# The last attention of a chain of four decoder blocks: maxima inside the scores' matmul, and outputs and softmax sums in one matmul

## The chip, the core and the metric

The kernel runs on one core of a Trainium2 chip. The metric is the time of one execution on the device in microseconds (us), and the median of several runs is quoted. The core's engines are TensorE (PE in the profile; its weight loads are PEld), VectorE (DVE), ScalarE (ACT), GpSimd (POOL) and SyncE (SP), which issues the DMAs.

## The reference

The reference runs four transformer blocks in a row on x (8 x 512 x 256), with cross attention to a context of the same shape. The first three blocks hold five attentions of 16 heads of 16 dimensions, and MLPs; the kernel runs them as stages 0 to 4, and nothing in them is changed. The change is in the last block, which has 16 heads of 64 dimensions, no scale, and no mask:

```python
def _L3_xattn_ref(hidden_states, key_value_states, wq, wk, wv, wo, norm_w):
    var = jnp.mean(jnp.square(hidden_states), axis=-1, keepdims=True)
    normed = hidden_states * jax.lax.rsqrt(var + EPS) * norm_w
    ...
    q = split_heads(normed @ wq)            # (8, 16, 512, 64)
    k = split_heads(key_value_states @ wk)
    v = split_heads(key_value_states @ wv)
    scores = jnp.einsum('bhqd,bhkd->bhqk', q, k)
    attn = jax.nn.softmax(scores.astype(jnp.float32), axis=-1).astype(scores.dtype)
    ctx = jnp.einsum('bhqk,bhkd->bhqd', attn, v)
    ctx = ctx.transpose(0, 2, 1, 3).reshape(b, q_len, N_HEADS * D_KV)
    return hidden_states + ctx @ wo
```

## The kernel before

The last stage is written out by hand for each engine, in functions whose names begin with `tail_`. It walks over 64 pairs of heads: n is the pair, b = n // 8 its batch of 512 tokens, m = n % 8 its place in the batch, and j (0 or 1) the head in the pair. Head 0 of a pair lies in partitions 0 to 63 and head 1 in 64 to 127, for q, k and the outputs alike. Each pair takes four steps, kt = 0 to 3, one for each tile of 128 keys; there are 256 steps. A "batch" below always means one b.

In a step TensorE does the following, in this order.

- `tail_exp_scores` (L908, L911) makes the scores of 128 keys against 512 queries for both heads, keys in partitions. L908 multiplies K by Q in float32, with a contraction over 64 rows for each head, into `psT[0]` and `psT[1]`. L911 adds the negative maximum of each query: `pick_max` has ones in one row of each half, and the bf16 row `mrows` holds the negative maxima, so that a matmul over 64 rows adds that row to all keys.
- `tail_max_scores` (L895) makes bf16 scores the other way round, queries in partitions, for the step five ahead. VectorE reduces them (`tail_maximum`, L1343) to the negative maxima, in columns 0 and 64 of `nmb`.
- `tail_fill` makes whatever the list `tail_extras` names for this step. It uses two PSUM buffers in turn (`small` and `psT[3]`). The kinds are: q and k (projections for two pairs ahead, kt 0 and kt 1, L635), s (the softmax sums of the pair before, kt 2, L877), m (transposes that bring the maxima of the next pair into rows, kt 3, L880), v (a V tile of 128 tokens and 8 heads for the next batch, L873, in kt 2 and kt 3 of m = 3 to 6), x (transposes of the normalised x of the next batch, L630), and y (the output projection of 128 tokens of the batch before, L642, in kt 2 and kt 3 of m = 1 and 2).
- `tail_outputs` (L923) multiplies V (64 columns a head) by the probabilities of the step before, in float32. Both heads write one buffer, head 0 into partitions 0 to 63 and head 1 into 64 to 127. There are two such buffers, `psO5 = [psO, psT[2]]`, used by pairs in turn.

ScalarE takes the exponentials of both heads in one instruction (L1081, 1024 columns) and copies q, k, m, x and half of V out of PSUM (`tail_take`). VectorE reduces the maxima, copies the other half of V, adds y to x, and for each pair takes the reciprocal of the sums (L1334) and multiplies the outputs by it (L1338). GpSimd adds the four tiles of probabilities of a pair (`tail_sum`, L1460); the fill s then sums them over the partitions with ones as weights (`onesf`), so that each of 64 rows of a head holds the sum. In float32, one matmul shows as two instructions in the trace.

Of the kernel before, what the change touches and what calls it, by code (L numbers as in the profile page):

```python
# [7 lines left out]
B = 8  # L8
# [147 lines left out]
def tail_extras(n, kt):  # L156
# [13 lines left out]
    if kt >= 2 and m in (1, 2) and b:  # L170
        names.append(f"y{b - 1}_{2 * m + kt - 4}")
    if kt >= 2 and 3 <= m < 7 and b + 1 < B:
        names.append(f"v{b + 1}_{2 * m + kt - 8}")
# [3 lines left out]
TAIL_FIRST = [f"x0_{c}" for c in range(C)] + ["q0", "k0", "q1", "k1"] + [f"v0_{i}" for i in range(2 * T)] + ["m0"]  # L177
TAIL_END = [f"s{PAIRS - 1}"] + [f"y{B - 1}_{t}" for t in range(T)]
# [111 lines left out]
def build(nc, x, ctx, ctxT, maskB, maskBT, maskS, maskST, vecs, wa, wm1, wm2, w5, eye, tri, triT, out):  # L290
    with ExitStack() as stack:
# [38 lines left out]
        tail_summed = semaphore("tail_summed")  # L330
# [62 lines left out]
        parts = sb("parts", [P, 8 * S + P], BF16)  # L393
        low5 = sb("low5", [P, 2, 8 * S])
# [22 lines left out]
        onesf = sb("onesf", [P, DL])  # L417
# [5 lines left out]
        Qf = low5[:, 0].rearrange("p (u a c n) -> p u a c n", u=2, a=2, c=C)  # L423
        Kf = low5[:, 1].rearrange("p (u a c n) -> p u a c n", u=2, a=2, c=C)
# [16 lines left out]
        V5 = [low5[:, i].rearrange("p (t n) -> p t n", t=T) for i in range(2)]  # L441
        o5 = [out5[:, i].rearrange("p (m n) -> p m n", m=NP) for i in range(2)]
        P5 = [probs[:].rearrange("p a j n -> p (a j) n")[:, 2 * i:2 * i + 2, :] for i in range(T)]
        pacc = [oN[:, 2 * i:2 * i + 2, :] for i in range(2)]
        V_flat = V[:].rearrange("p a t h d -> p (a t h d)")
        Q5 = [V_flat[:, i * S:(i + 1) * S] for i in range(3)]
        K5 = [V_flat[:, i * S:(i + 1) * S] for i in range(3, 6)]
        qb5 = [parts[:, i * S:(i + 1) * S] for i in range(2)]
        kb5 = [parts[:, i * S:(i + 1) * S] for i in range(2, 4)]
        mrows = [parts[:, i * S:(i + 1) * S] for i in range(4, 6)]  # L450
        nmb_flat = parts[:, 6 * S:8 * S]
        nmb = [nmb_flat[:, i * S:(i + 1) * S].rearrange("p (t n) -> p t n", t=T) for i in range(2)]
        pick_max = parts[:, 8 * S:8 * S + P]
# [4 lines left out]
        wo = Wo[:, 0:C * D].rearrange("p (c n) -> p c n", c=C)  # L458

# [167 lines left out]
        def _(pe):  # L627
# [215 lines left out]
            def tail_fill(name):  # L843
# [13 lines left out]
                if kind == "s":  # L857
                    pe.wait_ge(tail_summed, 3 * i + 3)
# [16 lines left out]
                elif kind == "s":  # L875
                    for j in range(2):
                        last = nc.tensor.matmul(dst[DL * j:DL * (j + 1), :], onesf[:], pacc[i % 2][:, j, :], start=True, stop=True)  # L877
# [7 lines left out]
            def tail_max_scores(at):  # L885
# [7 lines left out]
                for j in range(2):  # L893
                    rows = slice(DL * j, DL * (j + 1))
                    last = nc.tensor.matmul(psS[j], qb5[n % 2][rows, qt * P:(qt + 1) * P], kb5[n % 2][rows, :], start=True, stop=True)  # L895
                last.then_inc(tail_s_full, 1)

            def tail_exp_scores(at):
# [7 lines left out]
                for j in range(2):  # L906
                    rows = slice(DL * j, DL * (j + 1))
                    nc.tensor.matmul(psT[j], K5[n % 3][rows, kt * P:(kt + 1) * P], Q5[n % 3][rows, :], start=True, stop=False)  # L908
                for j in range(2):
                    rows = slice(DL * j, DL * (j + 1))  # L910
                    last = nc.tensor.matmul(psT[j], pick_max[rows, :], mrows[n % 2][rows, :], start=False, stop=True)  # L911
                last.then_inc(tail_st_full, 1)

            def tail_outputs(at):
# [3 lines left out]
                if kt == 0 and n >= 2:  # L918

                    pe.wait_ge(tail_o_scaled, n - 1)  # L920
                for j in range(2):
                    h = 2 * m + j
                    last = nc.tensor.matmul(psO5[n % 2][DL * j:DL * (j + 1), :], V5[b % 2][:, kt, h * DL:(h + 1) * DL],  # L923
                                            P5[kt][:, j, :], start=kt == 0, stop=kt == T - 1)
# [4 lines left out]
            pe.wait_ge(tail_set, 2)  # L929
# [5 lines left out]
            for i in range(2 * T):  # L935
                name = f"v0_{i}"
                pe.wait_ge(tail_small_read[tail_bank(name)], tail_fills(name) + 2)
# [621 lines left out]
```

## Time and profile before

| | before |
|---|---|
| median of 3 runs | 5233.54 us (5226.03 to 5235.08) |
| profiled execution | 5238.51 us |
| its span in the trace | 5236.7 us |
| TensorE matmul busy | 4648.7 us (89%) |
| VectorE, ScalarE, GpSimd busy | 3017.8, 2310.5, 963.7 us |
| first and last exponential of the last stage | 4023.0 and 5207.3 us |

Times in the rows are counted from the start of the span. The profiled execution is 2 us longer than its span and 5 us above the median. Busy time of matmuls counts an overlap of matmuls once and contains the way of the data through the array, so the distance between the starts of two groups is the better measure of what a group occupies. A "x4" in the timeline means four instructions merged into a line.

### The profile page before, as it was taken

The numbers are of one execution on the slowest core, as the hardware profiler recorded it, in microseconds if no ns is written. First come the engines' busy times: TensorE is split into PE (matmuls) and PEld (weight loads), VectorE is DVE, ScalarE is ACT, GpSimd is POOL, SyncE is SP. The second block draws the span as 40 slices with busy tenths as digits, with TensorE's granted clock in tenths as the row PEclk, the third lists the DMA queues.
The fourth block names the chain that finished last, engine by engine and source line by source line (L and its number), as shares of the span: only waits on it lengthen the run. The fifth ranks groups of instructions, "written<-read, shape, count | busy, mean of one in ns | idle before, by whom it ended". The sixth has DMA issues, their size and how long they took to land.

```text
span 5236.7 us, 70053 instructions
## 1 busy us (share of the span) xinstructions
PE 4648.7 (89%) x24484; PEld 1877.5 (36%) x24484; DVE 3017.8 (58%) x6690; ACT 2310.5 (44%) x3011; POOL 963.7 (18%) x831
## 2 busy tenths in 40 slices
PE   5898898888887989999888888888877999999999
PEld 2333333333332333343444433333333333333333
DVE  5766676556667767666455665445422545554554
ACT  3444454456664444434444444443432433333332
POOL 0111111101110111111111111110111433333333
PEclk9999999999999999999999999999988999999999
DMA  1111111121111100001111211110111000000000
GB/s 55 35 42 56 38 48 42 35 73 65 56 65 48 37 35 31 30 29 51 62 59 57 68 56 45 39 35 33 43 36 52 1 13 13 13 13 13 1 13 9
DMA packets 152323, 201.92 MB, mean 39 GB/s; under 512 B 18993, under 2 KB 102321, under 8 KB 150706
## 3 DMA queue, kind: packets, MB, share of 16 engines
q1 hardware_dynamic: 151986, 197.31, 11.2%
q8 instruction: 226, 3.70, 0.3%
q14 instruction: 111, 0.91, 0.1%
HBM read 128.86 MB, written 68.42 MB: 38 GB/s over the span
## 4 chain that ended last, share of the span: by engine, by line
PE 64%; DVE 14%; issue 12%; ACT 4%; DMA 4%; POOL 1%; SPq 1%; DVEq 0%; ACTq 0%; POOLq 0%
PE psO L707 7%; PE small L635 7%; PE psT L764 6%; PE small L642 6%; PE psS L663 6%; PE psT L682 5%; PE psT L908 4%; DVE out L1141 3%; PE psT L773 3%; PE small L773 3%; DVE nmb L1144 3%; PE psT L635 2%; PE psT L873 2%; PE psO L923 2%; PE psT L642 2%
## 5 line engine op out<-in xcount | busy, mean ns | idle before, releaser
L966 ACT ACTIVATE probs<-psT 128x1024 f32<-128x1024 f32 (+3 forms) x1280 | 1160.9, 961 | 1054.1 <-PE psT L682 858.4
L1144 DVE TENSOR_REDUCE nmb<-psS 128x2 bf16<-128x1024 f32 x512 | 627.8, 1226 | 332.7 <-PE psS L663 331.9
L682 PE MATMUL psT<-low 32*128 32x512 f32 (+3 forms) x5120 | 771.7, 621 | 49.7 <-ACT probs L966 28.2
L1141 DVE CUSTOM_DVE_ANT_0 out<-psS,pens_sb 128x512 f32<-128x512 f32 x1024 | 665.4, 687 | 81.4 <-issue 60.0
L663 PE MATMUL psS<-out 32*128 32x512 bf16 (+3 forms) x2560 | 494.1, 383 | 219.1 <-DVE nmb L1141 121.4
L707 PE MATMUL psO<-probs,V 128*32 128x512 f32 (+3 forms) x5120 | 673.6, 600 | 1.2 <-ACT probs L966 1.0
L1343 DVE TENSOR_REDUCE parts<-psS 128x2 bf16<-128x1024 f32 x256 | 314.9, 1230 | 522.0 <-PE psS L895 522.0
L1081 ACT ACTIVATE probs<-psT 128x1024 f32<-128x1024 f32 x256 | 262.2, 1024 | 526.0 <-PE psT L911 526.0
L663 PEld LDWEIGHTS psS<-out 32*128 32x128 bf16 x2560 | 121.1, 91 | 900.7 <-DVE nmb L1141 367.5
L764 PE MATMUL psT<-out,W 128*128 128x512 f32 x768 | 378.8, 618 | 0.5
L1460 POOL TENSOR_TENSOR oN<-oN,probs 128x1024 f32<-128x1024 f32 x128 | 300.7, 2349 | 316.1 <-ACT probs L1081 315.8
L996 ACT ACTIVATE low<-small,vec 128x256 f32<-128x256 f32 (+1 forms) x464 | 262.2, 617 | 204.2 <-PE small L635 204.2
L1154 DVE TENSOR_TENSOR probs<-probs,parts 128x1024 f32<-128x1024 f32 x256 | 315.5, 1232 | 59.8 <-ACT probs L966 51.4
L682 PEld LDWEIGHTS psT<-low 32*128 32x128 f32 x5120 | 252.2, 192 | 145.8 <-issue 77.7
L1409 POOL TENSOR_TENSOR var<-mhalf 128x4 f32<-128x4 f32 x80 | 17.0, 212 | 1527.3 <-ACT low L996 1527.3
L908 PE MATMUL psT<-V 64*128 64x512 f32 x1024 | 290.0, 643 | 2.2 <-ACT parts L1071 1.0
L1016 ACT ACTIVATE gel<-psT,vec 128x512 f32<-128x512 f32 x192 | 131.9, 687 | 323.9 <-PE psT L764 323.9
L1141 DVE CUSTOM_DVE_ANT_0 out<-psS,tri_row 128x384 f32<-128x384 f32 (+3 forms) x512 | 230.8, 487 | 58.9 <-issue 50.6
L635 PE MATMUL small<-hT,Wqkv 128*128 128x256 f32 (+1 forms) x656 | 242.9, 494 | 24.2 <-DVE low L1178 18.7
L642 PE MATMUL small<-Wo,oN 128*128 128x256 f32 x640 | 188.5, 435 | 81.8 <-POOL oN L1416 48.9
L1138 DVE MEMSET scratch<- 128x1 f32 x768 | 45.3, 59 | 357.8 <-PE psS L663 357.5
L1460 POOL TENSOR_TENSOR oN<-probs 128x1024 f32<-128x1024 f32 x64 | 150.5, 2351 | 422.7 <-ACT probs L1081 422.7
(163 smaller groups left out, 5822.6 us busy)
## 6 DMA issues: line engine op xcount, KB each, us to landing
o_mid<-out SPq DMA_DIRECT2D x160, 256.0 KB, 2.0
oN<-o_mid SPq DMA_DIRECT2D x160, 128.0 KB
oN<-r_mid SPq DMA_DIRECT2D x80, 256.0 KB
x_mid<-xe SPq DMA_DIRECT2D x40, 512.0 KB, 3.0
xw<-x_mid SPq DMA_DIRECT2D x36, 512.0 KB, 4.0
xe<-x_mid SPq DMA_DIRECT2D x36, 512.0 KB, 4.8
cT<-ctxT SPq DMA_DIRECT2D x20, 512.0 KB, 7.3
W<-wm SPq DMA_DIRECT2D x6, 1024.0 KB, 8.0
```

Source lines behind the costliest of these rows:

```text
L635: last = nc.tensor.matmul(dst[:, tokens], w[:, c, cols], src[:, c, tokens], start=c == 0, stop=c == C - 1)
L642: last = nc.tensor.matmul(dst[:, i * D:(i + 1) * D], src[:, c, t * P:(t + 1) * P], w[:, c, :], start=c == 0, stop=c == n - 1)
L663: last = nc.tensor.matmul(psS[e][:, 0:n], Qb[rows_of(j), q, a, c, qt * P:(qt + 1) * P], Kb[rows_of(j), q, c, 0:n], start=True, stop=True)
L682: last = nc.tensor.matmul(psT[j][:, q0:S], Kf[rows_of(j), q, a, c, kt * P:(kt + 1) * P], Qf[rows_of(j), q, a, c, q0:S], start=True, stop=p ...
L707: last = nc.tensor.matmul(psO[32 * j:32 * j + 32, q0:S], V[:, u.parity, kt, head(g, j), :], probs[:, i % 2, j, q0:S], start=kt == 0, stop= ...
L764: last = nc.tensor.matmul(psT[m % 2], W1[:, c, m * P:(m + 1) * P], hM[:, c, :], start=c == 0, stop=c == C - 1)
L908: nc.tensor.matmul(psT[j], K5[n % 3][rows, kt * P:(kt + 1) * P], Q5[n % 3][rows, :], start=True, stop=False)
L966: nc.scalar.activation(probs[:, i % 2, two, q0:S], psT_all[:, two, q0:S], ACT.Exp, scale=float(DH) ** -0.5)\
L1141: nc.vector.tensor_tensor_reduce(junk[:, e, 0:n], psS[e][:, 0:n], penalty, 1.0, -3.0e38, ALU.add, ALU.max, nmb4[:, g, qt, at:at + 1]).then ...
L1144: nc.vector.tensor_reduce(nmb4[:, g, qt, row:row + 33:32], psS_both[:, :, 0:n], AX, ALU.max)\
L1154: nc.vector.tensor_tensor(two, two, both, ALU.min).then_inc(sem["limited"], 1)
L1460: nc.gpsimd.tensor_tensor(pacc[n % 2], before, P5[kt], ALU.add).then_inc(tail_summed, 1)
```

## The change

Each head gets tiles of K and Q of its own with 128 rows. The other head's 64 rows of the K tile are zero except for one row of ones, and the same rows of the Q tile hold the negative maxima (the transposed row and zeros). One float32 matmul over 128 rows then gives scores less maxima, and `pick_max`, `mrows` and L911 go. V gets, between the 64 columns of each two heads, 64 columns of ones; a matmul of 128 columns then gives the outputs of a head in one half of the partitions and its sums in the other half. GpSimd's additions and the fill s go. Each head now has a PSUM buffer (`psO5[j]`), so there is only one set for all pairs. After a pair's last outputs VectorE copies the outputs and ScalarE the sums to SBUF; reciprocal and product work from there, in kt 2. V has one buffer of both halves of heads and not two; its fills come once a pair in kt 2, the even ones (first four pairs of heads) half a batch ahead, the odd ones in the batch itself. y moves to kt 3 of m = 1, 2 and 3 (the last with two), x to kt 3 of m = 5. New copies come for q, k and m, since each head has its own tile.

```diff
-    if kt == 1 and m == 5 and b + 1 < B:
+    if kt == 3 and m == 5 and b + 1 < B:
         names += [f"x{b + 1}_{c}" for c in range(C)]
-    if kt == 2 and n:
-        names.append(f"s{n - 1}")
...
+    if kt == 3 and 1 <= m < T and b:
+        names += [f"y{b - 1}_{t}" for t in ((0,), (1,), (2, 3))[m - 1]]
+    if kt == 2 and m < T:
+        names.append(f"v{b}_{2 * m + 1}")
+    if kt == 2 and m >= T and b + 1 < B:
+        names.append(f"v{b + 1}_{2 * (m - T)}")
...
-TAIL_FIRST = [...] + ["q0", "k0", "q1", "k1"] + [f"v0_{i}" for i in range(2 * T)] + ["m0"]
+TAIL_FIRST = [...] + ["q0", "k0", "q1", "k1"] + [f"v0_{2 * t}" for t in range(T)] + ["m0"]
...
+        def with_ones(kt, h):
+            return V5[:, kt, h // 2, DL * (h % 2):DL * (h % 2 + 2)]
+        def pairs5(kt, half):
+            at = V5[:, kt, 4 * half:4 * half + 4, :].rearrange("p m (a n) -> p m a n", a=3)
+            return at[:, :, 0:3:2, :]
...   tail_max_scores
-                    last = nc.tensor.matmul(psS[j], qb5[n % 2][rows, qt * P:(qt + 1) * P], kb5[n % 2][rows, :], ...)
+                    last = nc.tensor.matmul(psS[1 - j], qb5[n % 2][rows, qt * P:(qt + 1) * P], kb5[n % 2][rows, :], ...)
...   tail_exp_scores
-                    nc.tensor.matmul(psT[j], K5[n % 3][rows, kt * P:(kt + 1) * P], Q5[n % 3][rows, :], start=True, stop=False)
-                for j in range(2):
-                    rows = slice(DL * j, DL * (j + 1))
-                    last = nc.tensor.matmul(psT[j], pick_max[rows, :], mrows[n % 2][rows, :], start=False, stop=True)
+                    last = nc.tensor.matmul(psT[j], K5[n % 3][j][:, kt * P:(kt + 1) * P], Q5[n % 3][j], start=True, stop=True)
...   tail_outputs
-                if kt == 0 and n >= 2:
-                    pe.wait_ge(tail_o_scaled, n - 1)
+                if kt == 0 and n:
+                    pe.wait_ge(tail_o_out, n)
+                    pe.wait_ge(tail_sums_out, n)
...
-                    last = nc.tensor.matmul(psO5[n % 2][DL * j:DL * (j + 1), :], V5[b % 2][:, kt, h * DL:(h + 1) * DL],
-                                            P5[kt][:, j, :], start=kt == 0, stop=kt == T - 1)
+                    last = nc.tensor.matmul(psO5[j], with_ones(kt, 2 * m + j), P5[kt][:, j, :], start=kt == 0, stop=kt == T - 1)
...   ScalarE, tail_take
-                    nc.scalar.activation(Q5[i % 3], src[:], ACT.Copy)
+                    for j in range(2):
+                        nc.scalar.activation(Q5[i % 3][j][rows5(j)], src[rows5(j)], ACT.Copy)
                     last = nc.scalar.activation(qb5[i % 2], src[:], ACT.Copy)
...   (k likewise)
-                    last = nc.scalar.activation(mrows[i % 2], src[:], ACT.Copy)
+                    for j in range(2):
+                        last = nc.scalar.activation(Q5[i % 3][j][rows5(1 - j)], src[rows5(1 - j)], ACT.Copy)
...   ScalarE, new; called in kt 0, behind the fills' copies
+            def tail_sums(n):
+                act.wait_ge(tail_pv_done, T * (n + 1))
+                if n >= 2:
+                    act.wait_ge(tail_recip, n - 1)
+                for j in range(2):
+                    last = nc.scalar.activation(o_sum[n % 2][rows5(j)], psO5[j][rows5(1 - j)], ACT.Copy)
+                last.then_inc(tail_sums_out, 1)
...   VectorE, new; the first called in kt 1 ahead of the reduction, the second in kt 2 behind the fills
+            def tail_take_outputs(n):
+                dve.wait_ge(tail_pv_done, T * (n + 1))
+                if n >= 2:
+                    dve.wait_ge(tail_o_scaled, n - 1)
+                for j in range(2):
+                    last = nc.vector.tensor_copy(o_raw[n % 2][rows5(j)], psO5[j][rows5(j)])
+                last.then_inc(tail_o_out, 1)
+
+            def tail_scale(n):
+                b, m = divmod(n, NP)
+                dve.wait_ge(tail_sums_out, n + 1)
+                if n:
+                    dve.wait_ge(tail_o_scaled, n)
+                nc.vector.reciprocal(vtmp[:], o_sum[n % 2]).then_inc(tail_recip, 1)
+                dve.wait_ge(tail_recip, n + 1)
+                dve.wait_ge(tail_o_out, n + 1)
+                nc.vector.tensor_tensor(o5[b % 2][:, m, :], o_raw[n % 2], vtmp[:], ALU.mult).then_inc(tail_o_scaled, 1)
...   VectorE, before the stage
-            nc.vector.memset(pick_max, 0.0).then_inc(tail_set, 1)
+            nc.vector.memset(V5[:, :, :, DL:2 * DL], 1.0).then_inc(tail_set, 1)
+            for i in range(3):
+                for j in range(2):
+                    last = nc.vector.memset(K5[i][j][rows5(1 - j)], 0.0)
...
+                    last = nc.vector.memset(K5[i][j][DL * (1 - j):DL * (1 - j) + 1], 1.0)
...   VectorE, moments and normalising of the next batch's x
-                if m == 4 and kt == 2 and b + 1 < B:
+                if m == 5 and kt == 2 and b + 1 < B:
                     tail_normalise(b + 1)
...   GpSimd: tail_sum is gone
```

## Rows read from the trace of the kernel before

**Rows 1.** Windows view, one stretch: length; PE, PEld, DVE, ACT, POOL busy; clock; DMA.
```profile
4171.00:4319.00 148.00, 146.36 (x597) 53.17 (x594) 75.59 (x69) 54.96 (x75) 55.48 (x27) 1.00 0.03 11
```
**Rows 2.** Source view of L1081: shortest, median, longest ns; first and last start.
```profile
L1081 ACT ACTIVATE probs<-psT x256: 1024/1024/1027, 4023.0 to 5207.3; 128x1024 f32<-128x1024 f32 x128
```
**Rows 3.** Timeline of PE: a kt 2 and a kt 3 with V, then kt 0.
```profile
4228.66 1.13 PE L908 MATMUL psT<-V 64*128 64x512 f32 x4
4229.62 0.38 PE L911 MATMUL psT<-parts 64*128 64x512 bf16 x2
4229.84 0.38 PE L895 MATMUL psS<-parts 64*128 64x512 bf16 x2
4230.15 1.08 PE L877 MATMUL small<-oN,onesf 128*64 128x512 f32 x4
4231.16 1.98 PE L873 MATMUL psT<-pens_sb,cT 128*128 128x512 f32 x4
4233.07 1.08 PE L923 MATMUL psT<-probs,low 128*64 128x512 f32 x4
4234.08 1.13 PE L908 MATMUL psT<-V 64*128 64x512 f32 x4
...
4235.58 0.40 PE L880 MATMUL small<-identb,parts 128*128 128x128 bf16 x4
4235.81 1.94 PE L873 MATMUL psT<-pens_sb,cT 128*128 128x512 f32 x4
...
4238.69 1.13 PE L908 MATMUL psT<-V 64*128 64x512 f32 x4
...
4243.10 1.13 PE L908 MATMUL psT<-V 64*128 64x512 f32 x4
```
**Rows 4.** Timeline, the stage's prologue: fills back to back, then L895.
```profile
4007.65 1.88 PE L873 MATMUL small<-pens_sb,cT 128*128 128x512 f32 x4
...
4009.37 1.88 PE L873 MATMUL psT<-pens_sb,cT 128*128 128x512 f32 x4
...
4011.18 0.39 PE L895 MATMUL psS<-parts 64*128 64x512 bf16 x2
```
**Rows 5.** Timeline: kt 2 and kt 3 without V, and the step behind them.
```profile
4612.55 1.13 PE L908 MATMUL psT<-V 64*128 64x512 f32 x4
...
4615.91 1.13 PE L908 MATMUL psT<-V 64*128 64x512 f32 x4
...
4618.21 0.59 ACT L1071 ACTIVATE parts<-psT 128x512 bf16<-128x512 f32 x1
...
4618.85 1.13 PE L908 MATMUL psT<-V 64*128 64x512 f32 x4
...
4620.56 0.39 PE L895 MATMUL psS<-parts 64*128 64x512 bf16 x2 [0.36 <-DVE parts L1343]
```
**Rows 6.** Timeline of PE: a y, what follows it, the same y a batch later.
```profile
4186.51 3.72 PE L642 MATMUL psT<-gel,out 128*128 128x256 f32 x16
4190.16 1.08 PE L923 MATMUL psT<-probs,low 128*64 128x512 f32 x4
...
4339.80 1.56 PE L642 MATMUL psT<-gel,out 128*128 128x256 f32 x6
```
**Rows 7.** Timeline before the stage: VectorE's memset and normalising, TensorE's start.
```profile
3969.49 0.48 DVE L1358 MEMSET parts<- 128x512 uint32 x1 [3.12 <-DMA x_mid<-xe]
...
3977.11 1.14 DVE L1123 TENSOR_SCALAR xn<-xw,rstd 128x256 f32<-128x256 f32 x4 [1.98 <-POOL rstd L1447]
...
3985.22 1.11 PE L630 MATMUL small<-ident,xn 128*128 128x128 f32 x4 [19.57 <-DMA gel<-w]
```
**Rows 8.** Lines view from 4000 us on, by form: busy us, mean ns, idle before.
```profile
L1343 DVE TENSOR_REDUCE parts<-psS 128x2 bf16<-128x1024 f32 x256 | 314.9, 1230 | 522.0 <-PE psS L895 522.0
...
L1334 DVE RECIPROCAL vtmp<-small 128x512 f32<-128x512 f32 x63 | 210.8, 3347 | 6.8 <-PE small L877 6.8
...
L1325 DVE COPY low<-psT 128x512 f32<-128x512 f32 x32 | 22.1, 692 | 50.1 <-PE psT L873 49.2
```

More of the change, by code:

```diff
@@ L329, in build @@
         tail_pv_done = semaphore("tail_pv_done")
-        tail_summed = semaphore("tail_summed")
+        tail_o_out = semaphore("tail_o_out")
+        tail_sums_out = semaphore("tail_sums_out")
+        tail_recip = semaphore("tail_recip")
         tail_o_scaled = semaphore("tail_o_scaled")
@@ L893, in tail_max_scores @@
                 for j in range(2):
-                    rows = slice(DL * j, DL * (j + 1))
-                    last = nc.tensor.matmul(psS[j], qb5[n % 2][rows, qt * P:(qt + 1) * P], kb5[n % 2][rows, :], start=True, stop=True)
+                    rows = rows5(j)
+                    last = nc.tensor.matmul(psS[1 - j], qb5[n % 2][rows, qt * P:(qt + 1) * P], kb5[n % 2][rows, :], start=True, stop=True)
                 last.then_inc(tail_s_full, 1)
@@ L934, in _ @@
             tail_fill(TAIL_FIRST[-1])
-            for i in range(2 * T):
-                name = f"v0_{i}"
+            for t in range(T):
+                name = f"v0_{2 * t}"
                 pe.wait_ge(tail_small_read[tail_bank(name)], tail_fills(name) + 2)
@@ L945, in _ @@
                 if at:
-                    if at % (T * NP) == 1:
-                        for i in range(2 * T):
-                            name = f"v{n // NP}_{i}"
+                    if at > 1 and at % (T * T) == 1:
+                        half = at // (T * T) % 2
+                        for t in range(T):
+                            name = f"v{n // NP}_{2 * t + half}"
                             pe.wait_ge(tail_small_read[tail_bank(name)], tail_fills(name) + 2)
@@ L1054, in tail_take @@
                 i, part = (int(k) for k in (name[1:] + "_0").split("_")[:2])
-                if kind in "sy" or (kind == "v" and part % 2):
+                if kind == "y" or (kind == "v" and part % 2):
                     return
@@ L1085, in _ @@
             for at in range(T * PAIRS):
+                n, kt = divmod(at, T)
                 tail_exponentials(at)
-                for name in tail_extras(*divmod(at, T)):
+                for name in tail_extras(n, kt):
                     tail_take(name)
+                if kt == 0 and n:
+                    tail_sums(n - 1)
+            tail_sums(PAIRS - 1)
         @block.vector
@@ L1318, in tail_take @@
                 i, part = (int(k) for k in (name[1:] + "_0").split("_")[:2])
-                if kind not in "svy" or (kind == "v" and part % 2 == 0):
+                if kind not in "vy" or (kind == "v" and part % 2 == 0):
                     return
@@ L1372, in _ @@
                 b, m = divmod(n, NP)
+                if kt == 1 and n:
+                    tail_take_outputs(n - 1)
                 if at + T + 1 < T * PAIRS:
@@ L1469, in _ @@
             tail_rsqrt(0)
-            for n in range(PAIRS):
-                b, m = divmod(n, NP)
-                for kt in range(1, T):
-                    if m == 4 and kt == 1 and b + 1 < B:
-                        tail_rsqrt(b + 1)
-                    tail_sum(n, kt)
+            for b in range(1, B):
+                tail_rsqrt(b)
 def in_chunks(w):
```

87 lines of the change are left out of this document (34 added, 53 removed).

## The prediction

> **What bounds the kernel now.** The change touches only the last stage (the T5 attention), so I read that stage alone. First the windows view: in 148 us of this stage TensorE (the first busy figure) is busy for 146.4, VectorE for 75.6, ScalarE for 55.0 and GpSimd for 55.5, at a granted clock of 1.00 [rows 1]. So TensorE sets the time, the three other engines have room, and there is no clock to win back. The line of the exponentials gives the length: 256 steps of one key tile for one pair of heads, the first at 4023.0 and the last at 5207.3, so 1184 us for 255 steps, 4.64 us each [rows 2].
>
> Busy time of matmuls overlaps, so I did not cost anything by it. I went to the timeline of TensorE and took the distance from the start of one group to the start of the next; this is what a group really occupies. Reading it so, a step without fill is: scores for the exponentials at L908 and the rows of maxima at L911, 1.18 us together up to L895; the scores for the maxima at L895, 0.31; the outputs at L923, 1.01 [rows 3]. A fill stands between L895 and L923. The important thing to see is how little the packed groups cost. L908 holds four instructions (a float32 matmul is recorded as two), the two heads in different halves of the rows; from its start to that of L911 it takes 0.96 us. L923 has the two heads in different halves of the columns and also four instructions: 1.01 us. A fill of four instructions that use the full array takes 1.91 between other shapes [rows 3]. In the prologue such fills stand behind each other with nothing between: 1.72 from one to the next, 0.43 an instruction [rows 4]. So two instructions of the two halves run side by side, and four take the time of two. There are row pairs and column pairs, and this stage lives on both.
>
> The steps of a pair of heads are then (kt is the key tile): kt 0 and kt 1, with the fill of q or k, 4.41 each [rows 3]; kt 2 with the sums at L877 and a fill of V, 5.42; kt 3 with the maxima's transposes at L880 and a fill of V, 4.61; 18.85 in all [rows 3]. Without V fills kt 2 is 3.36 and kt 3 is 2.94, and in kt 0 of the next pair L895 starts 1.71 and not 1.18 after L908, because TensorE waits for VectorE's reduction L1343, which is late behind the reciprocal [rows 5]: 8.82 + 3.36 + 2.94 + 0.53 = 15.65 in all. A projection y between them takes 3.65 [rows 6]; two of these with a pair make 22.4. A batch has four pairs with V, two with y and two with neither: 75.4 + 44.8 + 31.3 = 151.5, and the x transposes some 1.9. The distance of the first y of two batches is 153.29 [rows 6], so the reading of the steps holds within 0.1.
>
> **The change part by part.**
>
> *Scores in 128 rows.* Two float32 matmuls per step that are packed by rows (0.96) and two bf16 ones (about 0.22; together 1.18) give way to two float32 matmuls in the full array. By the fills back to back that is 1.72 [rows 4]. From such a group to L895 (64 rows, bf16) it is 1.81 [rows 4], so 0.09 for the change of shape. New: 1.81 against 1.18, +0.63 a step.
>
> *Outputs and sums in one matmul of 128 columns.* The column pair (1.01) becomes two full matmuls, 1.72: no shape changes before the next scores, which are full too. +0.71 a step. A fill between L895 and the outputs no longer has a change of shape behind it: 1.72 and not 1.91, -0.19 where there is one.
>
> *The sums at L877 are gone*, with the ones of L877's weights. That is 3.36 less 2.50 (a bare step, 1.18 + 0.31 + 1.01), 0.86, or 1.01 where a fill follows [rows 3, 5]. GpSimd's additions go too; nobody but the sums and the probability buffers waited for them, so they are worth nothing of their own.
>
> New steps: a bare one is 1.81 + 0.31 + 1.72 = 3.84. With a q, k or V fill 5.56. The change puts one V fill into kt 2 of each pair, and y into kt 3. kt 3 has the transposes of the maxima, 0.23 [rows 3], so 4.07. There the next scores also wait for two copies of the maxima and not one. The exponential can start when the scores' group ends (busy time 1.98 for such a group), ends 1.02 later at 3.0, and two copies of 0.59 [rows 5] end at 4.2 if nothing overlaps, at about 4.08 if each starts a tenth before the end of the one before, as they now do. I take 4.08 and keep 4.25 as the upper bound.
>
> *VectorE and ScalarE.* Added per pair on ScalarE: one more copy each for q, k and the maxima, two for the sums, 5 x 0.59 = 3.0; on VectorE two copies of 0.69 (a copy of that size out of PSUM takes this at L1325) [rows 8]. By busy time ScalarE goes from 55 of 148 to about 79 of 178, VectorE from 76 to about 87 of 178. Both stay under half. The stall of 0.53 comes about where the steps behind the reciprocal are short: reciprocal and product (3.35 and 0.69) and the two reductions beside them (1.23 each) are 6.5 us of VectorE's queue, against 3.36 + 2.94 = 6.3 of TensorE's steps kt 2 and kt 3. The new steps give it 9.6, so this stall goes away.
>
> *One output buffer.* With psO and psT[2] holding one head each, the first outputs of a pair (in kt 1) wait until the last outputs of the pair before (end of kt 0) are copied out by both engines. What is queued behind them is all of TensorE. From the end of kt 0 TensorE has 3.84 us of scores, maxima and k fill; the copies take about 0.15 to start and 1.2 on ScalarE (q's copies are over by then) and 1.4 on VectorE, whose queue has them ahead of the next reduction. They are done 2.3 us early, so this costs nothing; if the cover were gone, each us of lateness would cost 64.
>
> *x a step group later.* The normalised x for the next batch is now made in kt 2 of m = 5, behind the reciprocal and product, 1.14 long [rows 7], and its transposes come in kt 3. VectorE: reduction (1.23) until 3.5 after the start of kt 2, scaling until 7.5, normalising until 8.7. TensorE reaches the transposes at 5.56 + 2.12 = 7.7. A wait of 1.0, and about 0.3 for the maxima behind it: 1.2 in each of seven batches.
>
> *A batch.* 8 x (3 x 5.56 + 4.08) = 166.1; four y at 16 x 0.215 = 3.44 are 13.8; x 1.9; the wait 1.2: 183.0 against 153.3, +29.7, six times. The first batch has no y: 169.2 against 4 x 18.85 + 4 x 15.65 + 1.9 = 139.9, +29.3. The last has no q and k for two pairs, and in the old order no V: 166.1 + 13.8 - 8 x 1.72 = 166.1 against 2 x 22.4 + 6 x 15.65 - 4 x 1.91 = 131.1, +35.0. In all 178.2 + 29.3 + 35.0 = 242.5. (The old side sums to 1191 for 256 steps, where the trace has about 1188.)
>
> *Around the loop.* Four V fills are no longer in the prologue: -4 x 1.72 = -6.9. The new memsets on VectorE (V's ones, the zeros and ones beside K): 512 words of a partition took 0.48 [rows 7], so 2048 take 1.9, six of 512 take 2.9, and the six of one row again 2.9 if a row costs what 128 do. That is 7.7 more at most, less 0.5 of what goes. VectorE is done at 3978.3 now and TensorE waits for the weights' DMA until 3985.2 [rows 7]. The memsets start when the x of the batch is still on its way, which hides more of them: no cost. If the DMA came earlier, up to 7 would show. The end: the last sums go over two copies and not over GpSimd and L877, the reciprocal then waits for these: +1 at most.
>
> Sum: 242.5 - 6.9 + 1.0 = +236.6 on the profiled execution's 5238.5. The median of the runs lies 5.0 below that, so 5233.5 + 237 = **5471 us**, 4.5% slower.
>
> A rule that would turn this: the Trainium skill ("TensorE: Matmul & The Clock Gate", Back-to-back issue gap) gives a sustained spacing of about 131 ns for matmuls of 512 columns in a stream of weight loads and matmuls, and 216 for isolated ones. With 131 for each of the two passes of a recorded instruction, an estimate from that page, a full group would take 1.05 and the sum would be 237 - 512 x 0.67 = -106. The rows have 0.43 an instruction in just such a stream, and 0.22 for bf16, so the trace goes by the other figure.
>
> **The rivals.**
>
> *Copies become the gate, 0.10.* ScalarE or VectorE reach the output copies late, and TensorE stands before the first outputs of each pair, or before the first scores for the second copy of the maxima. For it: both chains are new, one buffer has no slack beyond the 2.3 worked out, and 4.08 against 4.07 is no slack at all. Against: both engines are under half busy. Price: 0.5 to 1.2 a pair, 32 to 77 on top, 5503 to 5548.
>
> *Shapes cost less, 0.07.* The changes of shape of 0.09 and 0.10 around L895 vanish in the new order, since the neighbours are alike. 256 x 0.19 = 49 less, 5422; half of it 5447.
>
> *Full matmuls overlap, faster, 0.02.* Two full float32 groups on different banks would have to come closer than the fills do. The mechanism sits in L908 and L923 alone; it decides when a group takes less than 1.72 - 237 / 512 = 1.26. At 1.05, the spacing that would be needed for the sum of -106, it is 5128. Against it: L635 and L873, alternating between two banks, at 1.72.
>
> *It does nothing, 0.01.* The packed pairs turn out not to be side by side, or the added time falls into a wait of TensorE. Of waits there are 1.6 in 148 [rows 1], some 13 in the stage, so at most 13 can be absorbed.
>
> The forecast has 0.80; its own range is 5450 to 5495: 0.05 more or less on each step is 13 either way, the 4.25 for kt 3 adds 11, the memsets up to 7. For 8 in 10 I take 5445 to 5505, which reaches halfway into the cheaper case and just into the gate. Something near 0.2% (10 us) is what a measurement can tell: slower 0.97, within it 0.01, faster 0.02.
>
> **What the changed profile would show.** The two full groups at 1.72 from start to start and 1.81 up to L895; steps of 5.56, kt 3 near 4.08; the distance of y to y near 183; clock 1.00; TensorE's waits for copies of the outputs absent; one wait of about 1 us for xn per batch; PE still over 97% busy. The prediction is wrong if the groups take other than 1.7, or if the first outputs or scores of a pair have an idle time ended by ScalarE or VectorE.

## The result and the profile after

The change makes the kernel slower: 5496.48 us median of four runs (5496.02 to 5501.59), against 5234.31, a ratio of 1.0501 (95% interval 1.0489 to 1.0514), 262 us. I had said 5471, 4.5% slower, with a range of 5445 to 5505; the forecast's own range ended at 5495.

The page of the changed kernel; after the engines' busy time comes TensorE's clock in 40 slices:

```profile
span 5494.2 us, 68706 instructions
PE 4909.4 (89%) x23716; PEld 2085.5 (38%) x23716; DVE 3113.5 (57%) x6827; ACT 2519.1 (46%) x3331; POOL 513.2 (9%) x639
PEclk9999999999999999999999999999899999999999
```

TensorE is 260 us busier, GpSimd 450 less. The next view is that of windows, for the same stretch as [rows 1], and below it the exponentials' line, which answers to [rows 2]:

```profile
4171.00:4319.00 148.00, 148.00 (x418) 66.31 (x417) 70.15 (x67) 64.75 (x91) 1.61 (x4) 1.00 0.03 11
```

```profile
L1088 ACT ACTIVATE probs<-psT x256: 1024/1024/1027, 4012.5 to 5464.8; 128x1024 f32<-128x1024 f32 x128
```

In the stretch TensorE is busy without a gap, at the same clock of 1.00. From the first exponential to the last it takes 1452.3 us, and before 5207.3 - 4023.0 = 1184.3: the loop grew by 268.0. All the rest is small. The profiled executions differ by 5496.02 - 5238.51 = 257.5, since the stages ahead of this one, which are the same code, happened to end 6.8 us earlier in the second. (In six of the profiles here TensorE starts this stage between 3977.46 and 3985.75 us; 3985.22 before, 3978.32 after.) The stage's prologue is 3.7 shorter and its end the same, 29.4 from the last exponential to the end of the span in both.

The timeline of TensorE shows a step with a fill (kt 0; kt 1 and kt 2 take the same), and below it a kt 3 without y. They answer to [rows 3] and [rows 5]:

```profile
4600.54 1.88 PE L915 MATMUL psT<-gel,V 128*128 128x512 f32 x4
4602.35 0.39 PE L903 MATMUL psS<-parts 64*128 64x512 bf16 x2
4602.67 1.98 PE L648 MATMUL small<-hT,W 128*128 128x512 f32 x4
4604.49 1.02 PE L926 MATMUL psO<-probs,low 128*128 128x512 f32 x2
4605.35 1.02 PE L926 MATMUL psT<-probs,low 128*128 128x512 f32 x2
4606.21 1.88 PE L915 MATMUL psT<-gel,V 128*128 128x512 f32 x4
...
4670.21 1.88 PE L915 MATMUL psT<-gel,V 128*128 128x512 f32 x4
4672.02 0.39 PE L903 MATMUL psS<-parts 64*128 64x512 bf16 x2
4672.34 0.40 PE L888 MATMUL small<-identb,parts 128*128 128x128 bf16 x4
4672.58 1.08 PE L926 MATMUL psO<-probs,low 128*128 128x512 f32 x2
4673.49 1.02 PE L926 MATMUL psT<-probs,low 128*128 128x512 f32 x2
4674.42 1.98 PE L915 MATMUL psT<-gel,V 128*128 128x512 f32 x4
```

Read from start to start: outputs of both heads (L926) 1.72, scores (L915) 1.81, maxima (L903) 0.32, all as worked out. The fill takes 1.82 where I had 1.72, so the step is 5.67 and not 5.56. The kt 3 below takes 4.21 where I had 4.08. TensorE's waits for other engines between 4100 and 5150 us, by the view of waits (total us, times, longest; two more idle times of weight loads, 5.9 and 3.8 us, stand at the same places as the first two):

```profile
PE small L643 <- DVE xn L1144: 4.1, 6, 0.7
PE small L888 <- ACT hT L1064: 2.6, 6, 0.4
PEld psT L915 <- ACT gel L1079: 13.3, 20, 0.7
PEld psT L915 <- ACT V L1079: 6.7, 10, 0.7
```

The first two are the x of the next batch (1.1 a batch; I had 1.2), the last two the copies of the maxima, up to 0.7 of idle time of the weight loads before the next scores (20.0 us in 30 waits). There is no wait for the copies of the outputs or of the sums. The single buffer costs nothing.

### The profile page after: what moved, and what is told of

Read it like the earlier page. It is cut to its first block, busy times and chain, and to the rows that moved or that the text cites. A ratio compares the mean times of both kernels' runs of the same rounds, so it can differ in the third digit from the quotient of the medians.

```text
span 5494.2 us, 68706 instructions
## 1 busy us (share of the span) xinstructions
PE 4909.4 (89%) x23716; PEld 2085.5 (38%) x23716; DVE 3113.5 (57%) x6827; ACT 2519.1 (46%) x3331; POOL 513.2 (9%) x639
## 4 chain that ended last, share of the span: by engine, by line
PE 68%; DVE 12%; issue 11%; ACT 4%; DMA 3%; POOL 1%; SPq 1%; DVEq 0%; ACTq 0%; POOLq 0%
PE psT L915 8%; PE psO L720 7%; PE small L648 6%; PE small L655 6%; PE psT L777 6%; PE psS L676 5%; PE psT L695 5%; PE psO L926 4%; PE psT L926 4%; DVE out L1162 3%; PE psT L786 3%; PE small L786 3%; DVE nmb L1165 3%; PE psT L648 2%; ACT probs L969 2%
## 5 line engine op out<-in xcount | busy, mean ns | idle before, releaser
L915 PE MATMUL psT<-gel,V 128*128 128x512 f32 x672 | 318.3, 596 | 0.0
L926 PE MATMUL psO<-probs,low 128*128 128x512 f32 x512 | 264.4, 598 | 0.0
L648 PE MATMUL small<-hT,Wqkv 128*128 128x256 f32 (+1 forms) x656 | 241.0, 491 | 25.5 <-DVE low L1199 18.7
L926 PE MATMUL psT<-probs,low 128*128 128x512 f32 x512 | 261.4, 592 | 0.0
L1199 DVE TENSOR_TENSOR low<-low,small 128x512 f32<-128x512 f32 x160 | 109.8, 686 | 188.2 <-PE small L760 188.2
```

Source lines behind the costliest of these rows:

```text
L648: last = nc.tensor.matmul(dst[:, tokens], w[:, c, cols], src[:, c, tokens], start=c == 0, stop=c == C - 1)
L915: last = nc.tensor.matmul(psT[j], K5[n % 3][j][:, kt * P:(kt + 1) * P], Q5[n % 3][j], start=True, stop=True)
L926: last = nc.tensor.matmul(psO5[j], with_ones(kt, 2 * m + j), P5[kt][:, j, :], start=kt == 0, stop=kt == T - 1)
```

## The experiments

Each kernel was timed against the kernel before, four runs of it or, in two cases, ten; the ratio has its 95% interval. Steps are read from the timeline, as above.

**The two halves apart.** The changed kernel with the old scores:

```diff
-        last = nc.tensor.matmul(psT[j], K5[n % 3][j][:, kt * P:(kt + 1) * P], Q5[n % 3][j], start=True, stop=True)
+        nc.tensor.matmul(psT[j], K5[n % 3][rows, kt * P:(kt + 1) * P], Q5[n % 3][rows, :], start=True, stop=False)
+    for j in range(2):
+        rows = rows5(j)
+        last = nc.tensor.matmul(psT[j], pick_max[rows, :], mrows[n % 2][rows, :], start=False, stop=True)
```

> The changed kernel with the old scores: two float32 matmuls over 64 rows and two bf16 ones that add the maxima; outputs and sums stay in one matmul of 128 columns. Theory (TensorE's occupation sets the time, and the loss is the lost pairing): the scores take 1.18 and 0.09 for the change of shape behind the outputs, in place of 1.81, so 0.54 less a step, 138 less in 256 steps, and some 4 less for the shorter wait on the copies of the maxima: about 5354 us. Rival (the new copies of outputs and sums and the single output buffer gate the pairs): these are all still here, and little of the 262 us comes back, above 5430.

Measured: 5348.89 us, 1.0214 (1.0193 to 1.0235), 5 below the theory. Of the 262 us 148 come back, with the copies of outputs and sums and the single buffer in place, so these are not what costs the time. The extra copies of q, k and the maxima went with the new scores, so the median alone does not part them from the matmuls. The steps do: one with a fill takes 5.12 against 5.67, and 256 x 0.55 = 141. The timeline of TensorE, a step with the fill of k:

```profile
4640.38 1.13 PE L918 MATMUL psT<-V 64*128 64x512 f32 x4
4641.34 0.38 PE L921 MATMUL psT<-parts 64*128 64x512 bf16 x2
4641.55 0.38 PE L905 MATMUL psS<-parts 64*128 64x512 bf16 x2
4641.87 1.98 PE L650 MATMUL small<-cT,W 128*128 128x512 f32 x4
4643.69 1.02 PE L932 MATMUL psO<-probs,low 128*128 128x512 f32 x2
4644.55 1.02 PE L932 MATMUL psT<-probs,low 128*128 128x512 f32 x2
4645.50 1.13 PE L918 MATMUL psT<-V 64*128 64x512 f32 x4
```

The other half is the kernel before with the new scores alone:

```diff
-        nc.tensor.matmul(psT[j], K5[n % 3][rows, kt * P:(kt + 1) * P], Q5[n % 3][rows, :], start=True, stop=False)
-    for j in range(2):
-        rows = slice(DL * j, DL * (j + 1))
-        last = nc.tensor.matmul(psT[j], pick_max[rows, :], mrows[n % 2][rows, :], start=False, stop=True)
+        last = nc.tensor.matmul(psT[j], K5[n % 3][j][:, kt * P:(kt + 1) * P], Q5[n % 3][j], start=True, stop=True)
```

> The kernel before with only the scores changed: K and Q tiles of 128 rows for each head with the maxima in them; outputs, sums by GpSimd and the output buffers stay as before. Theory: 1.81 in place of 1.18 a step, less 0.05 for the smaller change of shape behind the outputs, 0.58 x 256 = 148, less the stall of 0.53 in two pairs a batch that goes away: about 5234 + 141 = 5375 us, and this and the other half add up to the whole. Rival: the halves do not add up, because one of them alone fills waits of TensorE; then this is below 5330 or above 5420.

Measured: 5433.6 us, 1.0379 (1.0355 to 1.0402). This misses my number by 59 us and falls on the rival's side of 5420: the halves come to 115 + 199 = 314 us, and the whole to 262. The rival's reason (one half fills waits) was not what the timeline shows. It shows this:

```profile
4649.62 1.98 PE L911 MATMUL psT<-gel,V 128*128 128x512 f32 x4
4651.53 0.39 PE L899 MATMUL psS<-parts 64*128 64x512 bf16 x2
4651.85 1.98 PE L639 MATMUL small<-hT,W 128*128 128x512 f32 x4
4653.77 1.08 PE L923 MATMUL psO<-probs,low 128*64 128x512 f32 x4
4654.78 1.98 PE L911 MATMUL psT<-gel,V 128*128 128x512 f32 x4
```

The scores, four instructions in the full array, take 1.91 here and 1.81 in the whole change, since here they stand behind the outputs' column pairs. A full group takes 1.72 between two full groups [rows 4], 1.81 or 1.82 with another shape on one side, and 1.91 or 1.92 with another shape on both. So the cost of a change of shape is paid on both sides of it. Here the array changes its shape four times a step (full, row pair, full, column pair, full), in the kernel before three times, in the first half and in the whole twice. A step with a fill takes 5.16, 0.75 more than before, where I had 0.58 more: 256 x 0.17 = 44 of the 59 us. Added waits are the smaller part: 18.6 us of idle weight loads at the copies of the maxima (4100 to 5150 us), in 12 waits of up to 1.6, because kt 3 is short here; TensorE itself stood idle 8.1 us there.

**Is it the shape?** The changed kernel with the scores for the maxima over 128 rows as well:

```diff
-        last = nc.tensor.matmul(psS[1 - j], qb5[n % 2][rows, qt * P:(qt + 1) * P], kb5[n % 2][rows, :], start=True, stop=True)
+        last = nc.tensor.matmul(psS[1 - j], qb5[n % 2][:, qt * P:(qt + 1) * P], kb5[n % 2][j], start=True, stop=True)
...
-        last = nc.scalar.activation(kb5[i % 2], src[:], ACT.Copy)
+        for j in range(2):
+            last = nc.scalar.activation(kb5[i % 2][j][rows5(j)], src[rows5(j)], ACT.Copy)
```

> The changed kernel, with the scores for the maxima over 128 rows too (the K tile of a head is zero in the other head's rows), so that no matmul of the loop but the transposes has another shape. Theory A (what I missed is that the first full group behind a group of another shape pays 0.10 more, 1.82 and not 1.72, because its weight load waits; leaving and returning cost 0.09 + 0.10 + 0.10 a step): the pair takes 0.43 in place of 0.22 + 0.30, so 0.08 less a step, about 5476 us. Theory B (the extra is that of going from bf16 to float32, not of the shape): the full bf16 pair costs 0.22 more and saves nothing, about 5550 us.

Measured: 5488.51 us, 1.0481 (1.0458 to 1.0504); the loop, first exponential to last, 1436.9 against 1452.3. A step:

```profile
4660.05 1.88 PE L914 MATMUL psT<-gel,V 128*128 128x512 f32 x4
4661.77 0.59 PE L902 MATMUL psS<-parts 128*128 128x512 bf16 x2
4662.20 1.88 PE L648 MATMUL small<-Wqkv,W 128*128 128x512 f32 x4
4663.92 0.59 PE L925 MATMUL psO<-probs,low 128*128 128x512 f32 x1
```

1.72, 0.43, 1.72: a full bf16 pair between float32 groups leaves them at 1.72, so it is the shape and not the type. The gain in the loop, 15, is near the 20 expected. In the median it is 8, and the intervals overlap, so the timeline carries this verdict and the median does not. In the profiled execution the loop starts 8.2 later than in the changed kernel (4020.7 against 4012.5): TensorE starts the stage 6.1 later (3984.46 against 3978.32) and the prologue is 2 longer. Behind a kt 3 without y the step takes 5.69 and not 5.58 here too, so this 0.1 has another cause than the shape.

**Place or width?** Two kernels with outputs of 64 columns and without the sums. They differ only in the place of head 1: in the first it lies in partitions 0 to 63 of its own buffer, as head 0 does, in the second in 64 to 127.

```diff
-        last = nc.tensor.matmul(psO5[j], with_ones(kt, 2 * m + j), P5[kt][:, j, :], start=kt == 0, stop=kt == T - 1)
+        last = nc.tensor.matmul(psO5[j][rows5(0)], V5[:, kt, m, 2 * DL * j:2 * DL * j + DL], P5[kt][:, j, :], ...)   # first
+        last = nc.tensor.matmul(psO5[j][rows5(j)], V5[:, kt, m, 2 * DL * j:2 * DL * j + DL], P5[kt][:, j, :], ...)   # second
```

> The changed kernel with outputs of 64 columns for each head, both in partitions 0 to 63 of their own buffers. The sums are left out: in their place ScalarE copies 64 x 512 values of a weight, so the result is another one. Theory (only the place of the two heads in the array counts, not the number of columns): the two still run one after the other, 1.72 and up to 0.2 for the changes of shape, 5496 to 5545 us. Rival (a matmul of 128 columns takes longer than one of 64): the group falls to about 1.0, near 5315 us.

Measured: 5573.44 us, 1.0642 (1.0624 to 1.066).

> The same, also without the sums, but head 1 goes to partitions 64 to 127 of its own buffer, so the heads are in different halves of the columns, and still in different buffers. Theory: they run side by side again, 1.01 in place of 1.72, against 0.2 for two more changes of shape: 0.5 less a step, about 5365 us. Rival (two buffers stand in the way of running side by side): 5496 us or more.

Measured: 5397.05 us, 1.031 (1.0291 to 1.0329). Timelines of the first and the second:

```profile
4647.20 1.07 PE L926 MATMUL psO<-probs,low 128*64 128x512 f32 x2
4648.11 1.02 PE L926 MATMUL psT<-probs,low 128*64 128x512 f32 x2
4649.06 1.98 PE L915 MATMUL psT<-gel,V 128*128 128x512 f32 x4
```

```profile
4646.04 0.64 PE L926 MATMUL psO<-probs,low 128*64 128x512 f32 x1
4646.04 0.64 PE L926 MATMUL psT<-probs,low 128*64 128x512 f32 x1
4646.52 0.59 PE L926 MATMUL psO<-probs,low 128*64 128x512 f32 x1
4646.52 0.59 PE L926 MATMUL psT<-probs,low 128*64 128x512 f32 x1
4647.05 1.98 PE L915 MATMUL psT<-gel,V 128*128 128x512 f32 x4
```

Half the columns in the same place save nothing: 1.86 for the two heads, and the narrow shape makes two more changes a step, so this is the slowest kernel of all. (Neither kernel computes the right result, since the sums are left out.) Put into the two halves of the columns, the heads' instructions start at the same time, and the group takes 1.01. That the buffers are two does not matter. What decides is whether two matmuls use different parts of the array. Both missed my number by some 30 us: the first because changes of shape cost more than the 0.2 I allowed (0.34 a step), the second mostly because kt 3 became so short that the weight loads stood idle 46.4 us for the copies of the maxima, in 31 waits of up to 1.6 (20.0 in the changed kernel), and TensorE itself 18.3.

All steps with a fill side by side. "Streaming" counts 0.43 for a float32 instruction in the full array, half of that for one of a pair, and 0.215 for a pair in bf16 (0.43 for two full ones):

| kernel | step us | streaming us | changes of shape | us each |
|---|---|---|---|---|
| before | 4.41 | 3.87 | 3 | 0.18 |
| first half (outputs and sums) | 5.12 | 4.73 | 2 | 0.20 |
| second half (scores) | 5.16 | 4.52 | 4 | 0.16 |
| the change | 5.67 | 5.38 | 2 | 0.15 |
| with full maxima | 5.58 | 5.59 | 0 | - |
| narrow outputs, one place | 6.01 | 5.38 | 4 | 0.16 |
| narrow outputs, two places | 5.16 | 4.52 | 4 | 0.16 |

The Trainium skill ("TensorEngine Tiling (Array Packing)", Key Properties) has the rule that changing the tiling mode drains the array. The rows agree in that a change takes time, 0.15 to 0.20 us in these kernels at a clock of 1.00; a drain as such is in no view.

**The copies of the maxima.** In the changed kernel VectorE makes one of the two copies:

```diff
-                    for j in range(2):
-                        last = nc.scalar.activation(Q5[i % 3][j][rows5(1 - j)], src[rows5(1 - j)], ACT.Copy)
+                    last = nc.scalar.activation(Q5[i % 3][0][rows5(1)], src[rows5(1)], ACT.Copy)
...   VectorE
+                if kind == "m":
+                    nc.vector.tensor_copy(Q5[i % 3][1][rows5(0)], src[rows5(0)]).then_inc(tail_m_taken, 1)
```

> The changed kernel, where VectorE makes one of the two copies of the transposed maxima and ScalarE the other. Theory (kt 3 takes 4.21 and not 4.08 since the next scores wait for the second copy, 10 to 20 us in all): the waits for these copies go, kt 3 falls to about 4.1, some 5 to 10 less than 5496 us. Rival (VectorE reaches the copy late, behind its reduction): kt 3 stays or grows, 5496 to 5510 us.

Measured: 5505.01 us, 1.0512 (1.0494 to 1.0529), no gain. Most kt 3 without y (L919 to L919) went from 4.21 to 4.16, and the waits of weight loads for ScalarE's copy from 20.0 to 11.7 us (4100 to 5150 us), but the loop took 1459.2, 6.9 more. This is the rival. In ten kt 3 VectorE had a V to copy in kt 2, which makes its reciprocal late, and with it the reduction and the copy of the maxima; in two more kt 2 has no fill and is short. One of the ten:

```profile
4202.42 3.34 DVE L1372 RECIPROCAL vtmp<-oN 128x512 f32<-128x512 f32 x1
4206.41 1.22 DVE L1380 TENSOR_REDUCE parts<-psS 128x2 bf16<-128x1024 f32 x1
4207.54 0.67 DVE L1348 COPY V<-small 64x512 f32<-64x512 f32 x1
```

The kt 3 here starts at 4203.33 and the next scores at 4208.32, 4.99 later and not 4.21. The ten take 4.98 or 4.99 and the two 5.33, 10.0 more than in the changed kernel; all other steps together take 3.1 less.

**Better kernels.** If TensorE's occupation sets the time, the packed kernel should be improved, not unpacked. First, GpSimd's last addition is written in bf16, so that the sums over partitions are a bf16 pair:

```diff
-    last = nc.tensor.matmul(dst[DL * j:DL * (j + 1), :], onesf[:], pacc[i % 2][:, j, :], start=True, stop=True)
+    last = nc.tensor.matmul(dst[DL * j:DL * (j + 1), :], onesb[:, 0:DL], pbf[i % 2][:, j, :], start=True, stop=True)
...
-    nc.gpsimd.tensor_tensor(pacc[n % 2], before, P5[kt], ALU.add)
+    nc.gpsimd.tensor_tensor(pbf[n % 2] if kt == T - 1 else pacc[n % 2], before, P5[kt], ALU.add)
```

> The kernel before, with the last of GpSimd's three additions of a pair written in bf16, so that the sums over partitions are two bf16 matmuls and not two float32 ones. The sums are rounded once to bf16 for each partition. Theory (TensorE's occupation sets the time): the fill falls from 0.91 or 1.01 to about 0.3, 0.6 to 0.7 x 64 = 38 to 45 less, about 5193 us. Rival (GpSimd's chain or the reciprocal behind it is what the pair waits for): within 10 us of 5234.

Measured: 5209.98 us, 0.9945 (0.9926 to 0.9963). The fill fell as expected, to 0.33 (4653.01 to 4653.34), but a part of the gain became a wait for VectorE's reduction. TensorE waiting for it in the loop (to 5200 us), before and here:

```profile
PE psS L895 <- DVE parts L1343: 6.8, 19, 0.4
```

```profile
PE psS L896 <- DVE parts L1344: 23.1, 26, 1.0
```

The 16 us that were added here are about what the time, 17 above the theory's 5193, lacks.

Then the product of outputs and reciprocals was moved behind the reduction of kt 3:

```diff
+                if kt == 3 and n:
+                    tail_scale(n - 1)      # the product alone; the reciprocal stays in kt 2
```

> The kernel with the sums in bf16, which came out 27 us faster and not 40, because TensorE's waits for the reduction of the maxima grew from about 20 to 56 us. Here VectorE multiplies the outputs after the reduction of kt 3 and not before it, which lets that reduction start 0.69 earlier. Theory (VectorE's reciprocal and product push the reduction behind TensorE in the pairs with short steps): half of the wait goes, about 12 less, 5198 us. Rival (the reciprocal alone is what is in the way): 5207 to 5212 us.

Measured: 5189.58 us, 0.9911 (0.9895 to 0.9928). The wait is down again. The gain of 20 is more than the 12 expected, and the drop in this view, 18, is most of it. (Of the waits from about 20 to 56 in the expectation, the view of weight loads, for the loop, has 20.2 before and 41.4 with the sums in bf16.) TensorE's own wait now:

```profile
PE psS L896 <- DVE parts L1348: 4.8, 19, 0.3
```

And by itself, on the kernel before, the fill of k next to that of q:

```diff
-    if kt == 1 and n + 2 < PAIRS:
+    if kt == 0 and n + 2 < PAIRS:
         names.append(f"k{n + 2}")
```

> The kernel before with the fill of k moved into kt 0, behind that of q; nothing else. Kt 1 then has no matmul of the full array between the row pairs and the column pairs. Theory (each change of shape costs about 0.1 before it and 0.1 behind it, whatever the kernel): kt 0 and kt 1 take 6.1 + 2.5 in place of 4.41 + 4.41, 0.2 less a pair, 12 less in 64 pairs, about 5223 us. Rival: a change of shape costs nothing by itself, or the bare kt 1 makes the reduction or the exponential late, and the time stays at 5235 or grows.

Measured: 5218.55 us, 0.9967 (0.9958 to 0.9977), with one visit to the full array less in each pair. The two fills take 1.81 each, and kt 1 is bare:

```profile
4621.64 1.98 PE L635 MATMUL small<-hT,W 128*128 128x512 f32 x4
4623.45 1.88 PE L635 MATMUL psT<-cT,W 128*128 128x512 f32 x4
4625.27 1.08 PE L923 MATMUL psO<-probs,low 128*64 128x512 f32 x4
4626.27 1.13 PE L908 MATMUL psT<-V 64*128 64x512 f32 x4
...
4628.77 1.13 PE L908 MATMUL psT<-V 64*128 64x512 f32 x4
```

The loop took 18 us less (5184.1 - 4017.9 against 1184.3), where 12 were expected. The steps kt 0 and kt 1 together take 8.63 and not 8.82, which makes the 12. The other 6 have nothing to do with shapes: before, the transposes of the next x stood behind the fill of k and waited for its copies on ScalarE (5.8 us, 7 times, by the view of waits), and here, with k in kt 0, this wait is gone.

The three together:

> The sums in bf16 and the late product (5190 us), and q and k together in kt 0 (which alone gave 0.3%); y and V stay where they were, so nothing waits for the buffer of the sums. Theory: the gains are of different parts of TensorE's time and add up, about 16 less, 5173 us. Rival (bare steps now follow each other and the exponential or the reduction is late): 5185 to 5195 us.

Measured: 5172.13 us, 0.9873 (0.9855 to 0.989). It adds up, the wait ahead of the transposes of x included, and this is the fastest kernel here, 1.3% below the one before.

Gathering y and V as well was tried in kt 3 and in kt 0, in both cases on top of these three:

```diff
-    if kt >= 2 and 3 <= m < 7 and b + 1 < B:
-        names.append(f"v{b + 1}_{2 * m + kt - 8}")
+    if kt == 3 and 3 <= m < 7 and b + 1 < B:      # or kt == 0; y likewise
+        names += [f"v{b + 1}_{2 * m - 6 + i}" for i in range(2)]
```

> The sums in bf16, the late product, q and k together in kt 0, and y and V two at a time in kt 3 behind the transposes: the full array is visited twice a pair and not four times. Theory (changes of shape add up): about 12 less for q and k and 14 less for 42 pairs with y or V, from about 5198 to 5172 us. Rival (two bare steps in a row make the exponential or the reduction late): the gain is lost again, 5195 to 5215 us.

Measured: 5235.27 us, 0.9994 (0.9985 to 1.0004). The whole gain is lost, though not by bare steps, as the rival had it. The fills take the two buffers in turn, so the second fill of kt 3, the first y or V, needs the buffer of the sums, which VectorE holds through its reciprocal. The view of waits:

```profile
PE small L874 <- DVE vtmp L1335: 46.5, 28, 1.7
PE small L643 <- DVE vtmp L1335: 23.2, 14, 1.7
```

> The gathered fills once more, but in kt 0: q, k and then y or V, two at a time, and only the transposes of the maxima in kt 3. With the fills gathered in kt 3 TensorE waited some 70 us for the buffer of the sums, which VectorE holds through its reciprocal. Theory: that wait was what ate the gain; in kt 0 the buffers are free in time, and changes of shape still add up: 14 less than with q and k together alone, about 5160 us. Rival (the copies of four fills in a row hold ScalarE or the buffers up): 5175 us or more.

Measured: 5214.53 us, 0.9952 (0.9934 to 0.9969). The wait for the buffer is gone, and the reduction is late in nearly every pair, since kt 1 to 3 are all short now and VectorE needs 3.35 for the reciprocal in them. Weight loads stood idle 82.2 us at the reduction, against 20.0 in the kernel of the three edits. My theory for this kernel was wrong, and its rival's place too:

```profile
PE psS L896 <- DVE parts L1348: 41.6, 64, 3.4
PEld psS L896 <- DVE parts L1348: 82.2, 62, 4.1
```

## Why the prediction was right, and by how much it was off

The mechanism held. TensorE sets the time of this stage, the pairs of heads run side by side where they use different halves of the rows or of the columns, and the change gives both up. The narrow outputs in one place and in two show it for the columns, the half with the old scores for the rows. The clock was 1.00 in every stretch of the loop from 4100 us on. The prices of the groups held too: 1.72 for the outputs, 1.81 for the scores behind full groups, 0.32 for the maxima.

The loop was to grow by 242.5 and grew by 268.0. The term that was off is that of the fills: "A fill between L895 and the outputs no longer has a change of shape behind it: 1.72 and not 1.91". I gave the whole 0.19 to the change of shape behind the fill. Half of it belongs to the one ahead, which is still there. The row for that is 1.82 after, and the kernel of the second half shows all three values by neighbours (1.72 in its prologue, 1.82 behind a row pair and ahead of the full transposes of x, 1.92 between two other shapes). In the 184 steps with q, k or V that is 184 x 0.11 = 20. A batch, by the first y of m = 3 in two batches that lie two apart (4272.53 and 4644.52), is 186.0 and was to be 183.0. These 3.0 are, by the starts of L915:

- 24 steps with q, k or V, 5.67 and not 5.56: +2.6.
- Four kt 3 with the transposes of the maxima alone, 4.21 and not 4.08, by the first outputs behind the transposes (0.91) and a small wait for the second copy of the maxima; the scores behind that wait take another 0.10: +0.9.
- The kt 3 with y, 7.59 twice and 11.05, and not 7.52 and 10.96: +0.2.
- The kt 3 with x, 6.41 and not 4.08 + 1.9 + 1.2 = 7.18: -0.8. The 1.9 of the kernel before held a wait of 0.8 for ScalarE's copies of k (5.8 us in seven), so I had counted a wait twice.

Six such batches make 18 of the missing time. The first batch was short by 6, as it has seven of the bare kt 3 and a first step of 6.84, and the last by 2.

The rest, point by point. The stall of the bare pairs went away, as expected: in the kt 0 behind the bare kt 3 L903 starts 1.92 after the scores (4674.42 to 4676.34), 0.1 more than elsewhere, where L895 before was 0.53 late, and between 4100 and 5150 us the view of waits has no idle time at L903 that VectorE ended. Copies of outputs and sums: hidden. The wait for the x of the next batch: 1.1 against 1.2 a batch. The prologue gave 3.7 and not 6.9. The first scores fall into a stretch with a granted clock of 0.50, in both kernels, and take 3.69 us to L903 now, against 2.26 (4020.48 to 4022.74) to L895; from the transposes of the maxima to these scores it is 1.98 against 1.39, one more copy; and the fills ahead of them give 1.4 less than worked out, in part by two waits of 0.27 for the copies of k. The memsets are hidden: VectorE's last step there ends 0.65 us before TensorE starts. The end cost nothing, where I had allowed 1.

The sum was thus short by 25.5 in the loop and 3.2 in the prologue, and 1 too long at the end; the median lies 25.5 above it, and the 2 that are left are within the spread of the runs. At 5496.5 it is 1.5 above the forecast's own range. It lies inside 5445 to 5505 because I had reached into the gate of copies, and that gate is not what raised it: here the wide range was luck.

Of the rivals, the gate of copies is there only in small: my own sign of it, idle time before the first scores of a pair that ScalarE ends, shows in the 20.0 us of idle weight loads, and is worth less than 0.2 in a bare kt 3 and the step behind it, not the 0.5 to 1.2 a pair of the rival. In two of the experiments, in which TensorE's kt 3 has less work, it is 18.6 us in 12 long waits and 46.4 us. It is hidden by the slow matmuls more than by engines with room. The cheaper changes of shape are out: they are dearer than I had them. The overlap of full matmuls by the closer spacing of the Trainium skill ("TensorE: Matmul & The Clock Gate", Back-to-back issue gap) is out as well: full float32 groups stand at 0.43 an instruction in the whole loop.

## What to carry to other kernels

Read what a matmul group costs from the start of one group to the start of the next, with its neighbours named: the same four instructions took 1.72, 1.82 or 1.92. Two matmuls in different halves of rows or columns cost as much as one, so widening a matmul of 64 rows or columns to do a second job on the way gives up its partner, where it had one: here 1.01 us became 1.72, and 1.18 became 1.81. And gather work of one array shape, but follow first who holds its buffers and which engine's long instruction the shorter steps uncover; here gathering fills gave 0.3% at one place, a third of it by a wait that went with the move, and lost more at two others.

## What was not expected of the hardware

A change between the full array, row pairs and column pairs costs 0.15 to 0.20 us, about half of it in the group ahead and half in the group behind (a full group of four takes 1.72, 1.81 or 1.82, and 1.91 or 1.92 with other shapes on neither side, one side and both). A type change between float32 and bf16 without a change of shape costs nothing that can be seen (1.72, 0.43, 1.72). Two column halves run side by side although they write different PSUM buffers (both start at 4646.04), as they do when they write one.
